# Softmax terms and the value table as half-precision pairs, with the terms passing through four slots of a head pair

## The diff under test

The exponentials are written twice by ScalarE: once as half precision into `ph[:, 0]`, once as float32 in place in `stage`. GpSimd subtracts the two and writes the rest, in half precision, to `ph[:, 1]`. The value table becomes a pair `val_hl`. `attend` adds the sums over two parts and the product over three of the four combinations of parts. `stage` has four slots of a head pair, `ph` room for 8 heads, where `prob` had room for 16. The counts are scaled by 16 inside the logarithm.

```diff
+STAGES = 4
+COUNT_UNIT = 16.0
...
-        val = sb("val", [P, DM], F32)
-        prob = sb("prob", [P, 2, PAIRS, GT], F32)
+        stage = sb("stage", [P, STAGES, 2, GT], F32)
+        ph = sb("ph", [P, 2, PAIRS, GT], F16)
+        val_hl = sb("val_hl", [P, 2, DM], F16)
...
+        PAIRS_OF = ((0, 1), (2, 3), (), (4, 5, 6), (7,), (), (), ())
...
+            def low_weights(i, a):
+                pool.wait_ge(s_exp, a * PAIRS + i + 1)
+                pr = slice(2 * (i % 4), 2 * (i % 4) + 2)
+                nc.gpsimd.tensor_tensor(ph[:, 1, pr, :], stage[:, i % STAGES], ph[:, 0, pr, :],
+                                        ALU.subtract).then_inc(s_pl, 1)
...
-            for p in range(EARLY):
+            for i in range(PAIRS):
+                if i in (1, 3, 5):
+                    piece_low(i // 2)
+                low_weights(i, 0)
+            for p in range(3, EARLY):
                 piece_low(p)
...
                 for i in range(UNITS):
+                    if a < GROUPS:
+                        for n in PAIRS_OF[i]:
+                            low_weights(n, a)
...
             def exps(i, a):
                 act.wait_ge(s_add, a * PAIRS + i + 1)
-                pr = prob[:, i // 4, 2 * (i % 4):2 * (i % 4) + 2, :]
+                need(act, s_att, a * 2 + i // 4)
+                pr = stage[:, i % STAGES]
+                nc.scalar.activation(ph[:, 0, 2 * (i % 4):2 * (i % 4) + 2, :], pr, ACT.Exp)
                 nc.scalar.activation(pr, pr, ACT.Exp).then_inc(s_exp, 1)
...
-                    if more and i < 5:
-                        exps((0, 2, 4, 5, 7)[i], a)
+                    if more and i < 5 and i != 2:
+                        exps((0, 2, None, 5, 7)[i], a)
...
                     if more and i == 2:
                         inverse_sums(0, a)
+                        exps(4, a)
...
             def add_counts(i, a, ps=psS):
-                q = i // 4
                 dve.wait_ge(s_sc, a * PAIRS + i + 1)
-                need(dve, s_att, (a - 1) * 2 + q + 1)
+                need(dve, s_pl, a * PAIRS + i + 1 - STAGES)
...
-                    nc.vector.tensor_scalar(val[:, :], val[:, :], scl[:, VL:VL + 1], None, ALU.mult).then_inc(s_val, 1)
+                    link(nc.vector.tensor_scalar(val_hl[:, 0], val, scl[:, VL:VL + 1], None, ALU.mult))
+                    nc.vector.scalar_tensor_tensor(val_hl[:, 1], val, scl[:, VL:VL + 1], val_hl[:, 0], ALU.mult,
+                                                   ALU.subtract).then_inc(s_val, 1)
...
             def attend(q, a, pa=psA, pz=psZ):
-                pe.wait_ge(s_exp, a * PAIRS + 4 * q + 4)
+                pe.wait_ge(s_pl, a * PAIRS + 4 * q + 4)
                 for c in range(2):
-                    for h in range(4):
-                        mm_z = mm(pz[HD * h:HD * (h + 1), c * GT:(c + 1) * GT], ones[:, 0:HD], prob[:, q, 4 * c + h, :],
-                                  start=True, stop=True)
+                    for b in range(2):
+                        for h in range(4):
+                            mm_z = mm(pz[HD * h:HD * (h + 1), c * GT:(c + 1) * GT], one_h[:, :], ph[:, b, 4 * c + h, :],
+                                      start=b == 0, stop=b == 1)
                 mm_z.then_inc(s_zs, 1)
                 for c in range(2):
-                    for h in range(4):
-                        head = (8 * q + 4 * c + h) * HD
-                        mm_a = mm(pa[HD * h:HD * (h + 1), c * GT:(c + 1) * GT], val[:, head:head + HD],
-                                  prob[:, q, 4 * c + h, :], start=True, stop=True)
+                    for b, v in SPLIT:
+                        for h in range(4):
+                            head = (8 * q + 4 * c + h) * HD
+                            mm_a = mm(pa[HD * h:HD * (h + 1), c * GT:(c + 1) * GT], val_hl[:, v, head:head + HD],
+                                      ph[:, b, 4 * c + h, :], start=b == 0 and v == 0, stop=b == 1)
                 mm_a.then_inc(s_att, 1)
```

More of the change, by code:

```diff
@@ L96, in tower @@
         wk_sb = dn_blk[:, 8:12]
-        pflat = prob[:, :, :, :].rearrange("p b h t -> p (b h t)")
-        wv_sb = pflat[:, 0:KC * DM].rearrange("p (k n) -> p k n", k=KC)
-        cmx = pflat[:, KC * DM:2 * KC * DM]
+        wv_sb = ph[:, :, :, :].rearrange("p b h t -> p (b h t)").bitcast(F32).rearrange("p (k n) -> p k n", k=KC)
+        cmx = stage[:, :, :, :].rearrange("p s h t -> p (s h t)")
         cm_rh = cmx.rearrange("p (r h) -> p r h", h=HEADS)
@@ L112, in tower @@
         scrap = h1[:, 1]
+        val = h1b[:, 0, 0]
         desc_i = h1b[:, :, :, :].rearrange("p a j n -> p (a j n)").bitcast(I32)
@@ L122, in tower @@
         one_b = sb("one_b", [P, 1], BF16)
+        one_h = sb("one_h", [P, HD], F16)
         iota_v = sb("iota_v", [P, P], F32)
@@ L209, in tower @@
         s_tg = [sem(f"s_tg{i}") for i in range(TILES)]
-        s_ms, s_mt, s_mtc = sem("s_ms"), sem("s_mt"), sem("s_mtc")
+        s_ms, s_mt, s_mtc, s_pl = sem("s_ms"), sem("s_mt"), sem("s_mtc"), sem("s_pl")
         s_sc, s_add, s_exp, s_zs, s_att, s_lnz, s_rz, s_zt, s_zu, s_yn, s_yh, s_yl = (sem(n) for n in (
@@ L308, in _ @@
             nc.gpsimd.memset(one_b[:, :], 1.0).then_inc(s_one, 1)
+            nc.gpsimd.memset(one_h[:, :], 1.0).then_inc(s_one, 1)
             nc.gpsimd.memset(ident[:, :], 0.0).then_inc(s_con, 1)
@@ L470, in ln_counts @@
                 act.wait_ge(s_scan, b + 1)
-                nc.scalar.activation(lnc[:, c], lnc[:, c], ACT.Ln, bias=lnb[:, 0:1]).then_inc(s_lnr, 1)
+                nc.scalar.activation(lnc[:, c], lnc[:, c], ACT.Ln, bias=lnb[:, 0:1],
+                                     scale=COUNT_UNIT).then_inc(s_lnr, 1)
                 act.wait_ge(s_lnr, b + 1)
@@ L758, in _ @@
             dve.wait_ge(ld["bv"], 16)
-            link(nc.vector.tensor_tensor(val[:, :], psA[:, :], bv_sb, ALU.add))
+            link(nc.vector.tensor_tensor(val, psA[:, :], bv_sb, ALU.add))
             dve.wait_ge(s_upt, 1)
@@ L764, in _ @@
             scales(WO, UP + 1, psZ[:, 0:2])
-            link(square_sum(ssq[:, VL:VL + 1], val[:, :], scrap))
+            link(square_sum(ssq[:, VL:VL + 1], val, scrap))
             dve.wait_ge(ld["gate"], 16)
@@ L788, in add_counts @@
             def add_counts(i, a, ps=psS):
-                q = i // 4
                 dve.wait_ge(s_sc, a * PAIRS + i + 1)
-                need(dve, s_att, (a - 1) * 2 + q + 1)
+                need(dve, s_pl, a * PAIRS + i + 1 - STAGES)
                 nc.vector.scalar_tensor_tensor(
-                    prob[:, q, 2 * (i % 4):2 * (i % 4) + 2, :], ps[:, :].rearrange("p (h t) -> p h t", h=2),
+                    stage[:, i % STAGES], ps[:, :].rearrange("p (h t) -> p h t", h=2),
                     inv[:, SC:SC + 1], lnc[:, a * GT:(a + 1) * GT].unsqueeze(1).broadcast_to([P, 2, GT]), ALU.mult,
@@ L1015, in _ @@
             transposes(psS, emb_sb).then_inc(s_et, 1)
-            pe.wait_ge(s_one, 2)
+            pe.wait_ge(s_one, 3)
             pe.wait_ge(ld["nw"], 16)
```

## The computation

```python
# x: 2048 token ids below 128; DM = 512, 16 heads of 32
h = rms_norm(rms_norm(emb[x]) @ proj.T)          # depends on the token id alone
n = layernorm(h)
q, k, v = heads(n, Wq, bq), heads(n, Wk, bk), heads(n, Wv, bv)
probs = softmax(q @ k.T * 32 ** -0.5 + causal)   # causal over the 2048 positions
h = h + (probs @ v) @ Wo + bo
m = layernorm(h)
y = relu(m @ up) ** 2 @ down + (m @ expert) * top2_sum(m @ gate)
out = h + layernorm(y) * gamma + beta
```

## The kernel as it stood

| What | Value |
|---|---|
| median of 3 runs | 600.88 us (600.77 to 601.03) |
| the profiled execution's own time | 600.83 us |
| its span | 598.7 us |
| mean granted clock of TensorE | 0.973 of full speed |
| PE busy | 560.3 us (94%) |
| DVE busy | 294.5 us (49%) |
| ACT busy | 254.2 us (42%) |
| POOL busy | 178.8 us (30%) |
| the chain that ended last | PE 82%, DVE 9%, ACT 4%, issue 2%, POOL 2% |

### Profiler output for the unedited kernel

One profiled execution on the slowest core, in us unless ns is written; L12 is line 12 of the kernel. 1 busy time (PEld: TensorE's weight loads), 2 busy tenths in 40 slices (PEclk: granted clock), 3 DMA queues, 4 the chain that ended last, 5 costly groups with the idle time before them and its releaser, 6 DMA issues.

```text
span 598.7 us, 10196 instructions
## 1 busy us (share of the span) xinstructions
PE 560.3 (94%) x4236; PEld 362.5 (61%) x4236; DVE 294.5 (49%) x622; ACT 254.2 (42%) x402; POOL 178.8 (30%) x165
## 2 busy tenths in 40 slices
PE   7877578798999999999999999999999999999994
PEld 5634446554676567665766576666665676567662
DVE  6865578645554346424543455334542553344214
ACT  3556634654354324532354235423642354323321
POOL 4315355576334031502241133213300322022101
PEclk9978897979999999999999999999999999999998
DMA  8958001000011001100100010001000100000000
GB/s 282 406 188 322 1 2 38 1 1 1 1 37 38 1 1 35 38 2 1 36 37 2 1 36 36 2 1 36 19 19 1 36 2 36 1 1 1 36 1 35
DMA packets 11984, 26.50 MB, mean 44 GB/s; under 512 B 2082, under 2 KB 2338, under 8 KB 11299
## 3 DMA queue, kind: packets, MB, share of 16 engines
q1 hardware_dynamic: 9570, 20.48, 9.4%
q0 software_dynamic: 1792, 4.33, 2.6%
q10 hardware_dynamic: 576, 1.05, 0.5%
HBM read 20.35 MB, written 5.51 MB: 43 GB/s over the span
## 4 chain that ended last, share of the span: by engine, by line
PE 82%; DVE 9%; ACT 4%; issue 2%; POOL 2%; DVEq 0%; POOLq 0%; ACTq 0%
PE bank L1167 26%; PE bank L1182 26%; PE bank L1201 6%; PE bank L1138 6%; PE bank L1107 4%; PE bank L1123 2%; PE bank L1129 2%; PE bank L1108 2%; PE bank L1009 1%; PE bank L996 1%; DVE tmpw L893 1%; POOL up_raw L346 1%; PE bank L1073 1%; DVE lnc L703 1%; PE bank L1013 1%
## 5 line engine op out<-in xcount | busy, mean ns | idle before, releaser
L1167 PE MATMUL bank<-xt,up_raw 128*128 128x256 f16 x1536 | 180.3, 275 | 0.0
L1182 PE MATMUL bank<-dn_raw,sq_hl 128*128 128x512 f16 x768 | 178.4, 383 | 0.1
L1167 PEld LDWEIGHTS bank<-xt,up_raw 128*128 128x128 f16 x1536 | 150.7, 99 | 24.2 <-issue 2.9
L1182 PEld LDWEIGHTS bank<-dn_raw,sq_hl 128*128 128x128 f16 x768 | 75.0, 98 | 86.9 <-issue 5.7
L858 DVE TENSOR_TENSOR sq_hl<-sqr,sq_hl 128x512 f16<-128x512 f32 x64 | 45.8, 716 | 125.8 <-ACT sq_hl L444 125.8
L554 ACT ACTIVATE relu<-bank 128x512 f32<-128x512 f32 x64 | 38.2, 597 | 145.2 <-PE bank L1167 145.1
L792 DVE SCALAR_TENSOR_TENSOR prob<-bank,inv,lnc 128x512 f32<-128x512 f32 x64 | 47.4, 748 | 62.4 <-PE bank L1108 62.4
L527 ACT ACTIVATE prob<-prob 128x512 f32<-128x512 f32 x64 | 39.9, 628 | 83.5 <-DVE prob L792 83.4
L351 POOL TENSOR_TENSOR yt_hl<-yn,yt_hl 128x512 f16<-128x512 f32 x14 | 16.6, 1187 | 130.3 <-ACT yt_hl L444 130.3
L1107 PE MATMUL bank<-oht,sc_hl 128*128 128x256 f16 x256 | 46.2, 277 | 1.9 <-DVE prob L792 1.3
L1138 PE MATMUL bank<-wo_raw,yt_hl 128*128 128x512 f16 x192 | 44.0, 379 | 1.5 <-POOL yt_hl L351 1.5
(11 more groups left out here) (211 smaller groups left out, 621.7 us busy)
## 6 DMA issues: line engine op xcount, KB each, us to landing
up_raw<-in_up SPq DMA_DIRECT2D x4, 1024.0 KB, 16.0
dn_raw<-in_down SPq DMA_DIRECT2D x2, 2048.0 KB, 14.8
out_rows<-fin SPq DMA_DIRECT2D x14, 256.0 KB, 2.0
ex_raw<-in_proj_t ACTq DMA_DIRECT2D x4, 256.0 KB, 5.2
dn_raw<-in_wq SPq DMA_DIRECT2D x1, 1024.0 KB, 8.7
dn_raw<-in_wk SPq DMA_DIRECT2D x1, 1024.0 KB, 12.8
prob<-in_wv SPq DMA_DIRECT2D x1, 1024.0 KB, 14.4
wo_raw<-in_wo SPq DMA_DIRECT2D x1, 1024.0 KB, 19.2
```

Source lines behind the costliest of these rows:

```text
L1167: last = mm(psU[n % 2][:, half_ * GT:(half_ + 1) * GT], up_hl[:, k, c // 4, h, w], xt[:, g % 2, b, k, :], start=k == 0 and h == b, stop=k ...
L1182: last = mm(psY[j][:, :], sq_hl[:, n % RING, h, t], dn_hl[:, 2 * i + half_, b], start=i == 0 and half_ == 0 and h == b, stop=i == UNITS - ...
```

## Timing with the edit

Run time went up by 4.5%.

The kernel after the change takes 628.49 us (626.81 to 628.98, 4 runs), beside 600.95 us (600.77 to 601.03, 4 runs) for the kernel before: a ratio of 1.0454, with a 95% interval of 1.0434 to 1.0474, so 27.5 us slower. The profiled execution is the fastest of the four (626.81 us), with a span of 625.0 us. The prediction was 602.4 us, with a range up to 607.

What follows compares the result with a forecast made beforehand. TensorE was taken to bound the kernel from about 122 us. Plus 8 us ahead of the units, plus 2.5 in group 0's units, minus 9 in attends gave about 1.5 us slower: 602.4 us, range 597.5 to 607.

Steps and rivals of the forecast that it cites:

- TensorE's products: In each attend on TensorE: half-precision products take 1.15 us instead of 1.86, saving about 0.7 us per call.
- where 0.44 were taken: In each attend on TensorE: the sums take four rounds of half-precision matmuls, 0.44 us.
- The added work there falls into idle time of both engines.: On the PE-bound stretch: 16 exponentials' worth per group instead of 8 and eight subtractions (1.19 us each) fit ScalarE's and GpSimd's idle time.
- the 9 us that the prediction booked as gain: On the PE-bound stretch: about 0.7 us saved in each of 13 attend calls, 9 us in all.
- Ahead of the units, plus 8 us forecast: Group 0's attention, before its units: nothing hides the added work; attention_out moves from 76.5 to about 84.5 us.
- The two causes named: Ahead of the units: GpSimd alternates subtractions with 2.14 us splits; pair 4's exponentials await the first attend, ph holding eight heads.
- Group 0's units take some 2 to 3 us more.: Group 0's units, bound by VectorE, ScalarE and GpSimd through the weight splits, lengthen by some 2 to 3 us.
- 8 + 2.5 - 9 = 1.5 us: Whole kernel: 8 us lost ahead of the units, 2.5 in group 0's units, 9 gained in attends; slower by about 1.5 us.

## Looking back

### Why the prediction was wrong

The main cause of the measured 27.5 us is that GpSimd got eight subtractions per group in a program that it works through in written order. They each wait for an exponential, stand between the splits of the weights and ahead of the small operations of the layer norm, and lengthen VectorE's operations that run beside them. With them taken out of GpSimd's program, the waits for them turned into waits for the exponentials, and the rest of the change kept, the kernel took 600.82 us in place of 628.49. Their time and their place both count, in different stages. Cut to one token each but left in place, they gave back 16.2 us (612.25 us, a single run); of the 14.6 us that its span shortened, 5.6 lie ahead of group 0's units and 7.7 in groups 1 to 5. In the units of group 0 the place decides more: there the short subtractions still left 84.2 us (85.5 after the change, 73.5 before), while with them gone it took 72.0. The Trainium skill says in "PSUM — Partial Sum Buffer", section "Engine vs sequencer instructions", that the queues of ScalarE, VectorE and GpSimd are strictly first in, first out. The trace agrees: GpSimd sat idle for 3.33 us with a split ready behind the waiting subtraction.

Point by point:

- TensorE's products. The prediction took 0.7 us off each attend. This step was right: 1.86 us became 1.21, and group 6, which loses nothing elsewhere, went from 62.70 to 61.38 us for its two. Four heads in different columns of the array run at once in half precision too: the 24 products of one attend took 0.66 us, where products that use all columns follow each other every 0.109 us. The sums took 0.55 us where 0.44 were taken.

- "The added work there falls into idle time of both engines." This step failed in groups 1 to 5. It asked only whether the last subtraction lands before attend, and it does: no attend of groups 1 to 5 waits for one. It did not ask what stands behind the subtractions. The norm's two small operations did, ScalarE waited for those, and TensorE 1.42 us at the end for mhl, the row maxima that the next group's scores need. With the two moved ahead, a group took 61.6 us instead of 63.1. That is 7.5 us for the five groups, most of the 9 us that the prediction booked as gain.

- Ahead of the units, plus 8 us forecast, plus 14.3 measured. The output product behind the attends was to start at 84.5 us; it started at 90.86. The two causes named were there: room of their own for the terms of group 0's pairs 4 to 7 brought about 4 us back, and subtractions cut to one token, between the splits, 4.5 us, counted from the first scores. A term that the sum lacked is GpSimd's hold on VectorE. Six operations on two elements, which work out the scales of the value table, 1.2 us in all before (0.15 to 0.17 each), took 7.6 us, five of them ending with the GpSimd operation beside them, and the first attend began at 69.9 us, not 66. With these scales moved ahead of the first subtraction it began at 64.7, or 11.8 us after the first scores and not 15.1, and the kernel took 623.23 us. So this term is worth about 3 us of the start. What remained with the subtractions gone, 8.1 us counted from the first scores, was not taken apart. The Trainium skill, in "SBUF — State Buffer", section "Who interferes with whom", says that VectorE and GpSimd share a pair of ports, that it is held for a whole instruction, and that the forms of tensor_scalar that use both pairs block fully. The trace agrees: 1.03 and 2.05 us for the operations that read tiles, 0.15 for the one that reads the accumulator bank. TensorE's clock has a small part at most: from the second attend to the second batch of gate products, which marks the start of group 0's units, the granted clock was 0.86 of full speed after the change and 0.98 before, and that stretch took 23.0 us against 22.0.

- "Group 0's units take some 2 to 3 us more." This is the largest miss: 12.0 us. The prediction gave an amount for the work added there, and alone that is indeed small (1.3 us with the subtractions cut to one token; 0.5 us for ScalarE's part). It passed over the place of the subtractions. The subtraction of pair 1 waits for an exponential that ScalarE writes at the end of the unit; both splits of the unit stand behind it, behind them VectorE's next pieces, which wait for their buffers, and behind those ScalarE's casts. In the first two units these casts came every 10.8 us and not every 6.6 as before, which is about 8.5 of the 12.0 us; with the subtractions gone they came every 6.6 again. Turning the order round gave back only 3.8 us: the attends then waited 4.74 and 5.36 us behind the splits, and GpSimd had no idle time left there for 15 us. TensorE's clock does not explain it: in group 0 it was granted 0.92 of full speed after and 0.91 before.

The sum forecast was 8 + 2.5 - 9 = 1.5 us. The stages of the profiled execution measured 14.3 + 12.0 + 5 x 0.27 - 1.3 = 26.3 us. So the gain of the products was sized rightly, and the steps that failed are the idle time of GpSimd and ScalarE in the later groups, the stretch ahead of the units, and group 0's units.

### What to carry to other kernels

When work is put on an engine that looks idle, list what stands behind it in that engine's written order and for what each new operation waits: here, in one stage with a loss of 12.0 us, making the added operations short gave back 1.3 us and turning their order round 3.8, while taking them out gave back all of it. Where GpSimd gets work, look for VectorE's short operations on tiles that run beside it, and allow for each taking as long as the GpSimd operation, as five of six did here. A gain on the bounding engine (here 0.65 us a call) is to be checked in a stage that has nothing else of the change in it, before a loss elsewhere is called a failure of the idea.

### What the runs showed of the hardware that was not expected

VectorE was busy 30.2 us longer after the change for one instruction more; without GpSimd's subtractions it was busy for 303.4 us, against 324.7 with them, and cut to one token each (0.20 us) for 308.9. Two-element operations of 0.17 us took 1.03 to 2.05 us, ending within 0.03 us of the GpSimd operation beside them. Cutting the subtractions to one token left one of them at 2.02 us, beside a split of 2.13 us: the splits hold VectorE up as the subtractions do.
